# Summing same-source messages within one tile of 128 edges, with the scatters chained and two gathers between them

**Profile.** The page is one execution under the profiler, slowest core; times in us unless marked ns, Lnnn a source line. Parts: engine busy times, 40 slices in busy tenths (PEclk is TensorE's granted clock), DMA queues, the critical chain, the costliest instruction groups (busy, mean ns, idle before and its releaser), DMA issues.

```text
span 6855.1 us, 125027 instructions
## 1 busy us (share of the span) xinstructions
PE 5711.8 (83%) x34916; PEld 4488.8 (65%) x34916; DVE 4489.0 (65%) x15852; ACT 2673.0 (39%) x6665; POOL 3876.1 (57%) x3601
## 2 busy tenths in 40 slices
PE   0388888888879999998999999999998777767777
PEld 0255555555556666666888888888887666656666
DVE  7244444444448999998555555555555888878888
ACT  0233333343425666665111111111112333357777
POOL 1578777777775444443333333333333777767776
PEclk9988888888889999999999999999999999999999
DMA  9533333333334555554222222222223777766666
GB/s 214 158 67 64 65 65 65 66 64 66 64 60 151 165 165 166 162 165 154 72 71 72 72 72 72 72 72 72 72 72 111 243 241 245 246 178 181 181 181 171
DMA packets 571153, 841.67 MB, mean 123 GB/s; under 512 B 177676, under 2 KB 255930, under 8 KB 570298
## 3 DMA queue, kind: packets, MB, share of 16 engines
q1 hardware_dynamic: 411846, 557.30, 26.2%
q0 software_dynamic: 158336, 232.35, 16.7%
q10 hardware_dynamic: 915, 51.38, 2.2%
HBM read 555.73 MB, written 336.12 MB: 130 GB/s over the span
## 4 chain that ended last, share of the span: by engine, by line
PE 38%; POOL 18%; DVE 16%; issue 16%; DMA 8%; ACT 2%; DVEq 1%; POOLq 0%; SPq 0%; ACTq 0%
PE bank L1587 10%; PE bank L1592 10%; PE bank L1499 8%; POOL x L670 7%; POOL rows L658 6%; POOL rows L703 4%; DMA rows<-x,wgidx 3%; PE bank L1655 2%; DMA x<-mout,sidx 2%; DMA rows<-z,wgidx 2%; DVE eq L1110 2%; DVE stats L844 2%; PE bank L1692 2%; DVE nstats L844 2%; PE bank L1630 2%
## 5 line engine op out<-in xcount | busy, mean ns | idle before, releaser
L703 POOL DMA_INDIRECT rows<-x,wgidx x1176 | 1166.7, 992 | 784.4 <-ACT xn L1276 456.3
L703 POOL DMA_INDIRECT rows<-h,wgidx x588 | 622.6, 1059 | 1344.0 <-DVE wgidx L1097 1178.7
L1110 DVE TENSOR_SCALAR eq<-node_no,win_key 128x512 fp32r<-128x512 f32 x2352 | 1012.9, 486 | 12.1 <-PE bank L1655 8.6
L1499 PE MATMUL bank<-low,eq 128*128 128x128 f32 x3920 | 967.7, 294 | 19.2 <-DVE eq L1110 18.4
L658 POOL DMA_INDIRECT rows<-in_x_dram,gidx x784 | 777.3, 991 | 284.2 <-issue 221.0
L1499 PE MATMUL bank<-high,eq 128*128 128x128 f32 x3920 | 897.8, 277 | 0.0
L844 DVE BATCH_NORM_STATS2 stats<-rows 128x6 f32<-128x128 f32 x1960 | 426.3, 280 | 596.8 <-DMA rows<-in_x_dram,gidx 533.4
L1499 PEld LDWEIGHTS bank<-low,eq 128*128 128x128 f32 x3920 | 757.9, 193 | 66.3 <-issue 47.8
L1499 PEld LDWEIGHTS bank<-high,eq 128*128 128x128 f32 x3920 | 759.2, 194 | 46.1 <-issue 46.1
L1655 PE MATMUL bank<-rows,eq 128*128 128x128 f32 x4704 | 583.3, 282 | 219.8 <-DMA rows<-z,wgidx 118.1
L703 POOL DMA_INDIRECT rows<-z,wgidx x588 | 611.5, 1040 | 257.7 <-issue 161.2
(11 more groups left out here) (153 smaller groups left out, 10945.1 us busy)
## 6 DMA issues: line engine op xcount, KB each, us to landing
na<-x SPq DMA_DIRECT2D x392, 256.0 KB
x<-nt SPq DMA_DIRECT2D x196, 256.0 KB
h<-no SPq DMA_DIRECT2D x196, 256.0 KB
na<-h SPq DMA_DIRECT2D x196, 256.0 KB
z<-no SPq DMA_DIRECT2D x196, 256.0 KB
na<-z SPq DMA_DIRECT2D x196, 256.0 KB
nb<-x SPq DMA_DIRECT2D x196, 256.0 KB
x<-no SPq DMA_DIRECT2D x196, 256.0 KB
```

The lines of the kernel that those rows point to most:

```text
L703: pool.indirect_dma_start(rows4(t)[:, s, :], None, of, bass.IndirectOffsetOnAxis(ap=wgidx[:, t.slot(4), s:s + 1], axis=0))\
L1110: ins = V.tensor_scalar(eq[:, t.slot(), s, :].bitcast(F32R), node_no[:, :], win(win_key, t)[:, s:s + 1], None, ALU.is_equal)
L1499: ins = T.matmul(to[:, f], eq[:, t.slot(), s, f].bitcast(F32R), part[:, t.slot(), s, :].bitcast(F32R), start=(s == 0 and part is low), sto ...
```

**Timings so far.**

| | before |
|---|---|
| median of 3 runs | 6858.94 us |
| span of the profiled execution | 6855.1 us |
| PE busy | 5711.8 us (83%) |
| DVE busy | 4489.0 us (65%) |
| ACT busy | 2673.0 us (39%) |
| POOL busy | 3876.1 us (57%) |
| share of L658 (gathers of the edge network) in the chain that ended last | 6% |
| share of L670 (scatters of the edge network) in it | 7% |
| share of L1499 (sums by `eq`, high and low) in it | 8% |

**Computes.**

```python
edge_index = jnp.stack([src, dst])
h = jnp.maximum(_layernorm(x, axis=-1), 0.0)
x = x + _L0_gnn_ref(h, edge_index, edge_attr_64, L0_gnn_W1, L0_gnn_b1, L0_gnn_W2, L0_gnn_b2)
...
# _L0_gnn_ref
row = edge_index[0]
col = edge_index[1]
msg = jnp.concatenate([x[row], x[col], edge_attr], axis=-1)
h = jax.nn.relu(msg @ W1 + b1)
msg_out = h @ W2 + b2
out = jax.ops.segment_sum(msg_out, row, num_segments=x.shape[0])
```

**Modification.** Sums and leaders by tile, scatters one after the other.

The equality matrix, the leaders and the sums are made within each tile of 128 edges and no longer across the four tiles of a turn. Two scatters of one turn can now hit the same node, so each waits until the one before it has landed. POOL starts two gathers ahead of each scatter, in place of eight gathers and then four scatters; it waits for what the scatters need at the head of the turn.

```diff
-            step, lag = edge_step(mlp, x, 8, mlp.xn_ready, x1, mout, 5, [(x1_set, 32), (dummies_set, 80)])
-            run(pool, Part(EDGE_TURNS, lag, step))
+            def mlp_step(at):
+
+                new, old = at(0), at(5)
+                if new:
+                    gate((mlp.gidx_ready, new.n + 1), (mlp.xn_ready, new.n - 1))
+                if old:
+                    gate((mlp.out_ready, old.n + 1), (mlp.sidx_ready, old.n + 1))
+                    if old.first():
+                        gate((x1_set, 32))
+                        gate((dummies_set, 80))
+                for s in range(4):
+                    if new:
+                        for k in (2 * s, 2 * s + 1):
+                            pool.indirect_dma_start(rows[:, new.slot(), k, :], None, x,
+                                                    bass.IndirectOffsetOnAxis(ap=gidx[:, new.slot(), k:k + 1], axis=0))\
+                                .then_inc(mlp.gathered[new.slot()], 16)
+                    if old:
+                        gate((mlp.scattered, 64 * old.n + 16 * s))
+                        pool.indirect_dma_start(x1, bass.IndirectOffsetOnAxis(ap=sidx[:, old.slot(), s:s + 1], axis=0),
+                                                mout[:, old.slot(), s, :], None, compute_op=ALU.add).then_inc(mlp.scattered, 16)
+            run(pool, Part(EDGE_TURNS, 5, mlp_step))
...
+            def tile_row(t, s):
+
+                b, k = divmod(s, 2)
+                return idx_row[:, t.slot(), :].rearrange("q (b p k) -> q b k p", k=2, p=128)[:, b, k, :]
+
+            def tile_equalities(t):
+
+                for s in range(4):
+                    ins = V.tensor_scalar(eq[:, t.slot(), s, 0:128].bitcast(F32R), tile_row(t, s), key[:, t.slot(), s:s + 1], None, ALU.is_equal)
+                return ins
+
+            def tile_leaders(steps, t):
+
+                later = rank[:, 0, 0:256].rearrange("q (p k) -> q k p", k=2)[:, 0, :]
+                for s in range(4):
+                    steps.inc(V.scalar_tensor_tensor(out=junk[:, s, 0:128], in0=tile_row(t, s), scalar=key[:, t.slot(), s:s + 1], in1=later,
+                                                     op0=ALU.is_equal, op1=ALU.mult, accum_out=cnt[:, s:s + 1]))
+                return leader_rows(steps, t)
...
-                    equalities(t).then_inc(mlp.eq_ready, 1)
+                    tile_equalities(t).then_inc(mlp.eq_ready, 1)
...
-                    leaders(lead, t).then_inc(mlp.sidx_ready, 1)
+                    tile_leaders(lead, t).then_inc(mlp.sidx_ready, 1)
...
-                    split_sums(bank[6], t4, 4).then_inc(mlp.summed, 1)
+                    for s in range(4):
+                        for part in (low, high):
+                            ins = T.matmul(bank[6][:, 128 * s:128 * s + 128], eq[:, t4.slot(), s, 0:128].bitcast(F32R), part[:, t4.slot(), s, :].bitcast(F32R),
+                                           start=(part is low), stop=(part is high))
+                    ins.then_inc(mlp.summed, 1)
```

More of the change, by code:

```diff
@@ L873, in leaders, with leader_rows @@
                                                      op0=ALU.is_equal, op1=ALU.mult, accum_out=cnt[:, s:s + 1]))
+                return leader_rows(steps, t)
+            def leader_rows(steps, t):
                 steps.inc(V.tensor_tensor(off[:, :], dummy_f[:, :], key[:, t.slot(), :], ALU.subtract))
```

**Estimate beforehand.** GpSimd sets the pace in the edge network; a loop through `mout` makes turns 23.3 us, not 18.0: +490 us over 93 turns, some +20 in the last five, -30 from VectorE, giving 7340 us (7240 to 7430).

**Outcome.** Change in run time: +8.5%.

The changed kernel took 7443.28 us (median of 4 runs, 7441.1 to 7452.09) and the kernel before 6857.58 us (median of 4): a ratio of 1.0855, 95% interval 1.084 to 1.0871. The change makes the kernel 8.5% slower.

The account below looks back on a forecast made before the run.

Parts of the forecast that it names:

- saved matmuls and comparisons shorten nothing by themselves: Edge network: TensorE and VectorE have slack and GpSimd sets the pace, so less work on them alone saves no time.
- The loop: Edge network, first gather through statistics to `mout`: 23.3 us a turn in place of 18.0, over 93 turns +490 us.
- the last turns: Last five turns, without gathers: chained scatters wait for landings, some 20 us more.
- VectorE's gain: Edge network: shorter VectorE work disturbs GpSimd less, at most 0.4 us a turn, -30 us.
- The scatters, each chained to the one before: Main part: no waiting, since one lands about 1.8 us after its issue ends and two gathers take 2.6 us.
- The other side: Edge network: `mout` ready before GpSimd reaches the turn's head, 18 us a turn stays, about 6835 us; chance of faster 0.03.

**Why the prediction was right about the mechanism and too low by 103 us.**

**The main cause.** The changed order on GpSimd puts the wait for the finished message sums (`mout`) at the head of the turn. ScalarE writes them behind the square roots of the newest turn, and those need that turn's last gather, which the change issues ahead of the last scatter only. GpSimd so waits once a turn for its own last gather, by way of VectorE and ScalarE. It sat idle 6.4 us a turn for this, and a turn took 24.03 us and not 18.11. With the new order alone put into the kernel before, the time was 7439 us; with the sums written ahead of the square roots in the changed kernel, 6912 us and not 7443. The prediction described this loop, and that part was right.

**The prediction held that saved matmuls and comparisons shorten nothing by themselves, since GpSimd sets the pace.** Right. The changed kernel can be held against the one that has the new order but the old sums over a whole turn: from 400 to 1900 us TensorE was busy 797 us and not 959, VectorE 370 us and not 514, and the two kernels took 7443 and 7439 us.

**The loop was forecast at 23.3 us a turn.** This is the step that failed: a term of the loop was put at nothing. The forecast had three terms: from the first gather to the end of the last one, 15.8 us; the landing of that gather, 1.6 us; from VectorE's statistics to the end of `mout` on ScalarE, 5.9 us. They measured 15.68, 1.59 and 5.92 us. A fourth was missing: between the end of `mout` and the start of GpSimd's next gather 0.84 us pass. Over 93 turns that is 78 us of the 103 us that the forecast was too low. With this term the forecast would have been 7418 us; the other 25 us come from two smaller terms, the last turns and VectorE's gain, judged below. The trace of before showed the same delay in a later stage, where GpSimd does wait for ScalarE again and again. Its timelines there, of GpSimd and of ScalarE:

```profile
2204.58 0.94 POOL L703 DMA_INDIRECT rows<-x,wgidx  x1 [2.25 <-ACT xn L1276]
```

```profile
2202.52 1.25 ACT L1276 ACTIVATE xn<-rows,nmr,rstd 128x128 f32<-128x128 f32 x3
```

ScalarE ends at 2203.77 and the gather starts at 2204.58, 0.81 us later. In the edge network too the trace of before had such a wait, behind the last gathers, for `mout` itself:

```profile
2006.14 0.60 ACT L1283 ACTIVATE mout<-bank 128x512 f32<-128x512 f32 x1 [2.84 <-PE bank L1499]
```

```profile
2007.65 1.56 POOL L670 DMA_INDIRECT x<-mout,sidx  x1 [6.19 <-ACT mout L1283]
```

Here 0.91 us lie between the end of `mout` at 2006.74 and the scatter.

**The scatters, each chained to the one before, were forecast not to wait while gathers lie between them.** Right: behind two gathers they started after the usual 0.30 us. With all eight gathers of a turn ahead of its four chained scatters, these waited 2.5 us each and the kernel took 7495 us. The Trainium skill, "Perfetto Trace Analysis", section "DMA Instruction — SWDGE (GPSIMD)", says that such an instruction ends in the profile when the last core has written its descriptors and not when the data has moved. The trace agrees: the last gather ended at 1217.49, and the statistics that need its rows started at 1219.08.

**The last five turns, which have scatters and no gathers, were forecast to lose some 20 us.** Too small: 33 us. The estimate had a landing of about 1.8 us ahead of each chained scatter; the idle time was 2.5 us. Fifteen such waits in place of gaps of 0.3 us make 15 x 2.2 = 33 us.

**Shorter work on VectorE was forecast to disturb GpSimd less and so to give 30 us back.** The effect exists and is smaller: the kernel with the new order and the old sums ended its last full turn 22 us later than the changed kernel, 0.24 us a turn, and the forecast had allowed up to 0.4. Of this the forecast could take off only what its own three terms did not hold already: they measured 23.19 us together and not 23.3, which is 11 us over 93 turns.

**The other side was put at about 6835 us, if `mout` came earlier.** It did not come earlier by itself: ScalarE's order holds it behind the newest turn. Where ScalarE's order was changed so that it comes earlier, the kernel took 6912 us, a little more than the 6859 us of the kernel before, so that even then the change did not pay. By the prediction's own terms, 20 us lost in the last turns and 30 us won on VectorE, this case would have stood at 6849 us and not at 6835.

Together: 78 us for the restart of GpSimd, 19 for the gain of 30 us of which the terms showed 11, 13 for the last turns, less 7 for a turn before that took 18.11 us and not 18.0 and for rounding: the 103 us between 7340 and 7443.

**What to carry to other kernels.**

When work is interleaved on an engine that sets the pace, look at where its waits now stand. Here a wait moved ahead of the work that feeds it, and that closed a loop through VectorE and ScalarE; savings on work that is no link of such a loop leave its length alone. Before pricing such a loop, follow every link back in program order on each engine (here ScalarE's step, in which an old result stood behind the newest one), and add for each link what it costs an engine to start again, taken from a place in the trace where that engine does wait. A chain of dependent scatters cost nothing in the changed kernel while two gathers filled the landing time, 16 us over the whole stage where GpSimd ran without the long wait, and 2.5 us a scatter where nothing filled it.

**What the runs showed of the hardware.**

In the changed kernel GpSimd took 0.84 us from the end of ScalarE's instruction to the start of its next indirect gather, and 0.81 us in a later stage of the kernel before. Where the next instruction was a scatter it was 0.91 us in the kernel before, and 1.05 us (1.17 us in the mean of 93 turns) with the wait moved behind two gathers. A scatter that adds 128 rows of 512 bytes was issued in 1.55 to 1.64 us in the turns shown of the changed kernel, and in up to 1.85 us in the kernel before; one that had to wait for the landing of the one before began about 2.5 us after its end. A gather took 0.94 to 0.98 us in the changed kernel. The first gather of a turn took 1.19 us (median) in the kernel with the new order and the old sums, where VectorE's 128x512 comparisons ran beside it; in the kernel before, two gathers beside the same comparisons took 0.97 and 1.11 us. The Trainium skill, "SBUF — State Buffer", section "SBUF: two separate sides", says that GpSimd cannot write the descriptors of its DMAs while VectorE runs an instruction in a mode that takes a port which the two share. Whether these comparisons run in such a mode, and whether a port was what held the gather, no run here shows.
